# Attention in a macaron block: row maxima from blocks of 64 queries of two heads, zeros on q's side instead of k's, k placed by three transfers, maxima split one step sooner

## The chip, the cores and the metric

The kernel runs on one core of a Trainium2 chip. A core has five engines that run side by side, each through its own queue: TensorE (PE) multiplies matrices, VectorE (DVE) and ScalarE (ACT) read its results, GpSimd (POOL) works on SBUF alone, SyncE (SP) issues transfers. Sixteen DMA engines carry these out. The metric is the device time of one execution in microseconds; lower is better.

## The reference

The reference applies three residual blocks to 32 sequences of 256 tokens of 128 features: a routed feed-forward block, an attention block, and the feed-forward block once more. Only the attention matters here:

```python
qkv = sn_dense(batch, W_qkv, u_qkv, sigma_qkv)          # x @ (sigma_param / sigma * W)
q, k, v = jnp.split(qkv, 3, axis=-1)                    # 16 heads of 8 features each
att = jnp.einsum('bhqd,bhkd->bhqk', q, k) * hd ** (-0.5)
att = jnp.where(causal[None, None] == 0, big_neg, att)
att = jax.nn.softmax(att, axis=-1)
x = jnp.einsum('bhqk,bhkd->bhqd', att, v)
x = sn_dense(x.transpose(0, 2, 1, 3).reshape(b, n, d), W_proj, u_proj, sigma_proj)
```

All of it is single precision. The input of the block is the layer norm of the residual stream, and the block's result is added to that stream.

## The kernel before

The program runs in stages: a preamble (weights, masks, constants), token statistics, a route and an expert stage, the attention (function `attention`), and a route and an expert stage again. A barrier of all engines stands between two stages.

The attention works through the 32 sequences (batches) one per turn, and a turn has `NP` = 12 steps, counted by u. All engines run the same turn function, each with its own share, and meet on semaphores. A turn b works on several batches at once: it lays out batch b+3 (transposes, q, k, v), takes the row maxima of batches b+1 and b+2, computes exponentials and the product with v for batch b, and projects batch b-1. The offset of a batch is o in the code. Four turns stand ahead of the loop and some behind it.

**q and k as bf16 rows.** Scores have to be exact to single precision, so q and k are each cut into three bf16 parts (`part`, six slices of 256 tokens). Six products of parts are summed, so a head of 8 features takes 48 rows of the array, and the two heads of a pair stack to `ROWS` = 96 rows. There are 8 pairs. Rows 96 to 127 hold the negated maximum (itself in three bf16 parts) on q's side (`qs`) and a selector on k's side (`kb`).

The way from `part` to these rows leads through DRAM. ACT makes the first and the middle parts (steps 2 and 4), POOL the last (step 5, L1082, semaphore `part_done`). SP waits for it, writes `part` to the DRAM tensor `qkd` with two transfers (L1025), waits until both have landed, and reads it back with twelve (L1032 and L1033): for each of the two heads three of k and three of q. The k tensor has room for both heads, and each head's rows hold zeros where the other head's keys stand, so that one product gives both heads' scores.

**Maxima.** For each batch the twelve tiles of `scores_by_query` go into two PSUM banks (`pp`) in turn: four tiles of two pairs for the first 128 queries (L1174, then the causal mask added by a product with the identity, L1176), and eight tiles of one pair for the last 128 queries against 256 keys (L1179, L1181). DVE takes each tile's maxima (L1328) into `mx`, and a bank is used again when that is done. `QUERY_TILES` says in which step which tile comes: tiles 0 to 6 of a batch in steps 5 to 11 of one turn, tiles 7 to 11 in steps 0 to 4 of the next. POOL cuts the 32 maxima per query into three bf16 parts in step 5 (L1089 to L1096), PE transposes them in step 7 (L1266), ACT copies them and sends them into `qs` (L1150).

**Exponentials.** `scores_by_key` computes the scores again with keys on the partitions and the maximum already subtracted (L1194, L1198), ACT takes the exponential (L1113), POOL puts zeros above the diagonal (L1071), and PE multiplies by v four steps later (L1215).

**Order.** On PE a step is: the step's tile of `scores_by_query`, its tile of `scores_by_key`, a product with v if one is due, and the small products of the layout. On POOL it is: the mask of the step, then what else the step has; in step 5 that is L1082 and then the split. On SP a turn is: load of the batch b+4 (`xa`), load of `xr`, the writes and reads of q and k of batch b+3, and the write of finished rows.

## Time and profile before

| | us |
|---|---|
| Time before, median of 3 runs | 1388.43 (1385.75 to 1392.88) |
| Profiled execution | 1388.82 |
| its span in the trace | 1387.1 |

| Engine | busy us over the span | share |
|---|---|---|
| PE | 1040.0 | 75% |
| DVE | 774.2 | 56% |
| POOL | 677.1 | 49% |
| ACT | 539.1 | 39% |

The shares are means over stages with different limits, so they say little about any one of them. The page divides the span into 40 equal slices of 34.7 us; the attention fills slices 13 to 30. A row of the timeline has its start and its duration in us, the engine, the line, the operation, what is written and what is read; in brackets stands how long the engine was idle before it and what it waited for. "SPq" is the queue from which SP issues transfers: the duration there is that of the issue, not of the transfer.

### The profile page before, as it was taken

The numbers are of one execution on the slowest core, as the hardware profiler recorded it, in microseconds if no ns is written. First come the engines' busy times: TensorE is split into PE (matmuls) and PEld (weight loads), VectorE is DVE, ScalarE is ACT, GpSimd is POOL, SyncE is SP. The second block draws the span as 40 slices with busy tenths as digits, with TensorE's granted clock in tenths as the row PEclk, the third lists the DMA queues.
The fourth block names the chain that finished last, engine by engine and source line by source line (L and its number), as shares of the span: only waits on it lengthen the run. The fifth ranks groups of instructions, "written<-read, shape, count | busy, mean of one in ns | idle before, by whom it ended". The sixth has DMA issues, their size and how long they took to land. (4 is left out here: it accounts for less than half of the span.)

```text
span 1387.1 us, 31774 instructions
## 1 busy us (share of the span) xinstructions
PE 1040.0 (75%) x8556; PEld 775.3 (56%) x8557; DVE 774.2 (56%) x2209; ACT 539.1 (39%) x1142; POOL 677.1 (49%) x1121
## 2 busy tenths in 40 slices
PE   3478539988871688888888888888885925998883
PEld 2476328877760245555555555555543714887773
DVE  4676873333322567767777777777644694333321
ACT  0124203333221366555555555555551502333321
POOL 3450027777674145545555555555551004777765
PEclk9558759999995599999999999999995956999997
DMA  4440001111120333233333333333300001111112
GB/s 138 119 129 0 0 12 45 43 44 44 43 42 14 87 85 91 83 95 93 92 92 92 92 92 92 92 92 92 90 18 9 0 0 30 44 45 44 43 44 29
DMA packets 115796, 84.37 MB, mean 61 GB/s; under 512 B 13763, under 2 KB 105979, under 8 KB 115750
## 3 DMA queue, kind: packets, MB, share of 16 engines
q1 hardware_dynamic: 95846, 59.48, 15.8%
q0 software_dynamic: 9728, 19.23, 5.7%
q10 hardware_dynamic: 10176, 5.11, 1.3%
q8 instruction: 21, 0.34, 0.1%
q14 instruction: 25, 0.20, 0.1%
HBM read 53.32 MB, written 30.67 MB: 61 GB/s over the span
## 5 line engine op out<-in xcount | busy, mean ns | idle before, releaser
L1328 DVE TENSOR_REDUCE at_mx<-at_pp 128x2 f32<-128x512 f32 (+1 forms) x384 | 261.3, 688 | 151.7 <-PE at_pp L1176 86.3
L1071 POOL TENSOR_SCALAR_AFFINE_SELECT at_pt<-at_pt 128x256 f32<-128x256 f32 (+1 forms) x384 | 183.1, 485 | 244.8 <-ACT at_pt L1113 243.8
L1113 ACT ACTIVATE at_pt<-at_pm 128x512 f32<-128x512 f32 x384 | 224.5, 597 | 156.3 <-PE at_pm L1194 110.9
L775 POOL DMA_INDIRECT e_x<-rows,e_gi x160 | 158.1, 988 | 52.4 <-issue 47.9
L877 DVE TENSOR_SCALAR e_xn<-e_x 128x128 f32<-128x128 f32 x150 | 53.4, 356 | 224.7 <-DMA e_x<-rows,e_gi 182.1
L854 PE MATMUL e_ps_y<-w,e_ht 128*128 x1152 | 161.0, 283 | 0.0
L845 PEld LDWEIGHTS e_ps_h<-e_xnt,e_w1own 128*128 128x128 f32 x1168 | 157.7, 196 | 4.5
L845 PE MATMUL e_ps_h<-e_xnt,e_w1own 128*128 128x128 f32 x1168 | 157.0, 278 | 0.0
L816 ACT ACTIVATE e_ht<-e_ps_h 128x512 f32<-128x512 f32 x146 | 87.2, 598 | 162.8 <-PE e_ps_h L845 162.8
L854 PEld LDWEIGHTS e_ps_y<-w,e_ht 128*128 128x128 f32 x1152 | 141.1, 193 | 1.8
L811 ACT ACTIVATE e_xnt<-e_ps_x 128x128 f32<-128x128 f32 x148 | 41.1, 277 | 222.2 <-PE e_ps_x L836 222.2
L1179 PE MATMUL at_pp<-at_kb,at_qs 96*128 96x512 bf16 x256 | 100.4, 392 | 27.0 <-DVE at_mx L1328 25.4
L1215 PE MATMUL at_po<-at_pt,at_vp 128*32 128x256 f32 (+1 forms) x2048 | 111.1, 335 | 0.0
L1194 PE MATMUL at_pm<-at_qs,at_kb 128*128 128x256 bf16 x512 | 98.1, 273 | 0.4 <-ACT at_pt L1113 0.3
L779 POOL COPY e_gi<-gidx 128x4 int32<-128x4 int32 x4 | 0.6, 185 | 194.5 <-POOLq L59 194.5
L798 POOL DMA_INDIRECT out_dram<-e_y,e_si x72 | 74.2, 1030 | 37.7 <-issue 26.0
L798 POOL DMA_INDIRECT x<-e_y,e_si x72 | 73.8, 1025 | 36.9 <-issue 28.5
L836 PE MATMUL e_ps_x<-ident,e_xn 128*128 128x128 f32 x148 | 46.9, 317 | 47.5 <-DVE e_xn L877 41.0
L1215 PEld LDWEIGHTS at_po<-at_pt,at_vp 128*32 128x32 f32 x2048 | 53.8, 110 | 49.8 <-issue 22.3
L888 DVE SCALAR_TENSOR_TENSOR e_y<-e_ps_y,e_x 128x128 f32<-128x128 f32 x144 | 41.3, 287 | 64.1 <-PE e_ps_y L854 63.9
L654 DVE SCALAR_TENSOR_TENSOR r_beats<-r_ps_b,r_amax,tie 128x256 f32<-128x256 f32 x128 | 56.9, 482 | 33.6 <-PE r_ps_b L595 33.6
L1174 PE MATMUL at_pp<-at_kb,at_qs 96*128 96x256 bf16 x256 | 53.1, 291 | 28.3 <-DMA at_qs<-at_qkd 28.3
(269 smaller groups left out, 1961.3 us busy)
## 6 DMA issues: line engine op xcount, KB each, us to landing
at_qkd<-at_part SPq DMA_DIRECT2D x64, 192.0 KB, 3.0
at_kb<-at_qkd SPq DMA_DIRECT2D x64, 96.0 KB
at_qs<-at_qkd SPq DMA_DIRECT2D x64, 96.0 KB
rows<-ts_x ACTq DMA_DIRECT2D x16, 264.0 KB, 2.8
rows<-at_x SPq DMA_DIRECT2D x32, 132.0 KB, 2.2
ts_x<-in_x_dram SPq DMA_DIRECT2D x16, 256.0 KB, 3.2
at_xa<-x SPq DMA_DIRECT2D x32, 128.0 KB, 2.6
at_kb<-at_qkd SPq DMA_DIRECT2D x64, 64.0 KB
```

The source lines that it names most:

```text
L654: v.scalar_tensor_tensor(beats[j][:, :], ps_b[k][:, j, :], amax[:, ds(b * TPB + j, 1)], c.tie[:, j, :], ALU.subtract, ALU.is_gt, accum_out ...
L775: pool.indirect_dma_start(x_row[k][:, :], None, rows, bass.IndirectOffsetOnAxis(ap=gi[k // HU][:, k % HU:k % HU + 1], axis=0)).then_inc(x_ ...
L798: pool.indirect_dma_start(y_dram, bass.IndirectOffsetOnAxis(ap=si[h][:, k % HU:k % HU + 1], axis=0), y_row[k][:, :], None, bounds_check=T ...
L816: a.activation(hid_t[k][:, :, :], ps_h[k][:, :, :], ACT.Gelu).then_inc(gelu, 1)
L845: last = te.matmul(ps_h[k][:, f, :], w1_own[s][:, f * P:(f + 1) * P], xn_t[k][:, :], start=False, stop=(f == FC - 1), skip_group_check=True)
L854: last = te.matmul(ps_y[k][:, :], hid_t[k][:, f, :], c.w2[:, ds(e, 1), f, :].rearrange("p a d -> p (a d)"), start=False, stop=(f == FC - 1))
L1071: g.affine_select(out=tile, in_=tile, compare_op=ALU.is_ge, fill=0.0, base=0, pattern=[[0, n], [1, P]], channel_multiplier=-1).then_inc(ma ...
L1113: a.activation(pt[u % RING][:, :], pm[u % 2], ACT.Exp, scale=SCALE).then_inc(exped, 1)
L1179: te.matmul(out, qs[s][0:ROWS, v - 4, P:S], kb[s][0:ROWS, v - 4, :, :].rearrange("p r q -> p (r q)"), start=True, stop=False, skip_group_c ...
L1194: last = te.matmul(out[:, i * S:(i + 1) * S], kb[s][:, g + 2 * w + i, r, 0:P], qs[s][:, g + 2 * w + i, :], start=True, stop=True)
L1215: last = te.matmul(out[32 * j:32 * j + 32, (half + 1) * S - cols:(half + 1) * S], values[:, w // 2, at:at + 32], src[:, i * cols:(i + 1) * ...
L1328: v.tensor_reduce(out, src, axis=AX.X, op=ALU.max).then_inc(maxed, 1)
```

## The change

**Blocks of 64 queries.** The maxima of a batch now come from four blocks of 64 queries. For block i only the first 64(i+1) keys are multiplied. A product has the two heads of a pair side by side in its 128 output partitions, 64 queries each. There are eleven tiles: one with all 8 pairs (block 0, 64 keys), two with 4 pairs (block 1, 128 keys), four with 2 pairs (block 2, 192 keys) and four with 2 pairs (block 3, 256 keys). Step 4 has no tile.

**Zeros on q's side.** `qs` now has, for each pair, 4 blocks of 128 columns: 64 queries of one head, then 64 of the other, with zeros in the other head's rows. `kb` has lost its dimension of heads: each pair's keys stand once, for both heads. Since the heads now lie on partitions side by side, the weights of q and k are laid out in another order in the preamble, the masks get patterns of 64 queries, and the products with v read their exponentials in four runs of 64.

**Transfers.** q's parts go to a DRAM tensor `qd` that has room for the zeros, with one transfer per head in runs of 64 bf16 values, k's parts to `kd` with one transfer. Nine transfers read them back: six of 16 partitions for q and three (48, 32 and 16 partitions) for k. The zeros of `qd` are written once, at the start of the attention, from a cleared `qs`, and SP waits for them.

**The split.** POOL cuts the maxima in step 4 rather than 5. PE transposes them in four pieces of 24 rows rather than two of 48.

**The start.** The fill of `kb` by ACT and its clearing by DVE in the first turns are gone; DVE clears one `qs` and fills `kb`'s spare rows at the very start, and POOL's clear of `qs`'s spare rows covers twice the columns.

```diff
-        QUERY_TILES = [[(1, 7)], [(1, 8)], [(1, 9)], [(1, 10)], [(1, 11)], [(2, 0)],
+        QUERY_TILES = [[(1, 7)], [(1, 8)], [(1, 9)], [(1, 10)], [], [(2, 0)],
                        [(2, 1)], [(2, 2)], [(2, 3)], [(2, 4)], [(2, 5)], [(2, 6)]]
+        QUERY_BLOCK = [(2, 0), (3, 0), (2, 1), (3, 1), (2, 2), (2, 3), (3, 2), (3, 3), (1, 0), (1, 1), (0, 0)]
+        PAIRS = [8, 4, 2, 2]
+        NV = len(QUERY_BLOCK)
...
-        qs = [sb(f"qs{k}", [P, HP, S], BF16) for k in range(NQ)]
-        kb = [sb(f"kb{k}", [P, HP, 2, S], BF16) for k in range(NQ)]
+        qs = [sb(f"qs{k}", [P, HP, 4, 2 * QB], BF16) for k in range(NQ)]
+        kb = [sb(f"kb{k}", [P, HP, S], BF16) for k in range(NQ)]
...
             sp.wait_ge(zeroed, NZ)
+            sp.wait_ge(ready, 1)
+            for h in range(2):
+                sp.dma_start(qd[h].rearrange("(a g) t n -> a g (t n)", g=HP), qs[0][0:48, :, :, :].rearrange("p g i w -> p (g i w)")).then_inc(blank, 16)
+            sp.wait_ge(blank, 32)
...
                     for r in range(2):
-                        sp.dma_start(qkd[h][6 * 64 * r:6 * 64 * (r + 1), :].rearrange("(t w) n -> w t n", t=6),
-                                     part[h][64 * r:64 * r + 64, :, :]).then_inc(part_out[h], 16)
-                    wait(sp, part_out[h], dma_count(n, 2, 2)(h))
-                    src = qkd[h].rearrange("(a g) n -> a g n", g=HP)
-                    for r in range(2):
-                        for row, size in ((0, 24), (24, 16), (40, 8)):
-                            to, q0, k0 = 48 * r + row, 48 * r, 48 * (r + 1) - size
-                            sp.dma_start(kb[q][to:to + size, :, r, :], src[k0:k0 + size, :, :]).then_inc(qk_in[q], 16)
-                            sp.dma_start(qs[q][to:to + size, :, :], src[q0:q0 + size, :, :]).then_inc(qk_in[q], 16)
+                        own = slice(64 * r, 64 * r + 64)
+                        sp.dma_start(qd[h][own, :, :].rearrange("w t (i z n) -> w (t i) z n", i=4, z=2)[:, :, r, :],
+                                     part[h][own, 0:3, :].rearrange("p t (i n) -> p (t i) n", i=4)).then_inc(part_out[h], 16)
+                    sp.dma_start(kd[h].rearrange("(t w) n -> w t n", t=3), part[h][:, 3:6, :]).then_inc(part_out[h], 16)
+                    wait(sp, part_out[h], dma_count(n, 2, 3)(h))
+                    k_from = kd[h].rearrange("(a g) n -> a g n", g=HP)
+                    for to, size in ((0, 48), (48, 32), (80, 16)):
+                        for t in range(size // 16):
+                            sp.dma_start(qs[q][to + 16 * t:to + 16 * t + 16, :, :, :].rearrange("p g i w -> p g (i w)"),
+                                         qd[h][:, t, :].rearrange("(a g) n -> a g n", g=HP)).then_inc(qk_in[q], 16)
+                        sp.dma_start(kb[q][to:to + size, :, :], k_from[48 - size:48, :, :]).then_inc(qk_in[q], 16)
...
-                    if u == 5 and has(1):
+                    if u == 4 and has(1):
...
+                    i, at = QUERY_BLOCK[v]
+                    pairs, keys = PAIRS[i], QB * (i + 1)
+                    for w in range(pairs):
+                        te.matmul(out[:, w * keys:(w + 1) * keys], qs[s][0:ROWS, pairs * at + w, i, :],
+                                  kb[s][0:ROWS, pairs * at + w, 0:keys], start=(w == 0), stop=False, skip_group_check=True)
...
+            v.memset(qs[0][0:ROWS, :, :, :].bitcast(F32), 0.0).then_inc(ready, 1)
+            for k in range(NQ):
+                v.memset(kb[k][ROWS:P, :, :], 0.0).then_inc(wiped, 1)
+            dve.wait_ge(wiped, NQ)
+            for k in range(NQ):
+                v.memset(kb[k][ROWS:ROWS + 3, :, :], -1.0).then_inc(ready, 1)
```

How the order of instructions moves. In SP's queue, in the part of a turn that moves q and k, this stood before (sizes are partitions or rows by elements; the six reads shown come twice):

```order
L1025 DMA at_qkd<-at_part 64x6x256 x2
L1032 DMA at_kb<-at_qkd 24x8x256
L1033 DMA at_qs<-at_qkd 24x2048
L1032 DMA at_kb<-at_qkd 16x8x256
L1033 DMA at_qs<-at_qkd 16x2048
L1032 DMA at_kb<-at_qkd 8x8x256
L1033 DMA at_qs<-at_qkd 8x2048
```

In the same place there is now:

```order
L1041 DMA at_qd<-at_part 768x1x64 x2
L1043 DMA at_kd<-at_part 128x3x256
L1048 DMA at_qs<-at_qd 16x8x512 x3
L1050 DMA at_kb<-at_kd 48x2048
L1048 DMA at_qs<-at_qd 16x8x512 x2
L1050 DMA at_kb<-at_kd 32x2048
L1048 DMA at_qs<-at_qd 16x8x512
L1050 DMA at_kb<-at_kd 16x2048
```

Three writes stand where there were two, and nine reads where there were twelve, each to 16 partitions or a multiple of 16.

On POOL, from the mask of step 4 (tile `pt4`) to that of step 6 (`pt6`), this stood before:

```order
L1071 AFFINE_SELECT at_pt4<-at_pt4 128x2x128
L1071 AFFINE_SELECT at_pt5<-at_pt5 128x512
L1082 TENSOR_TENSOR at_part0<-at_rest0,at_part0 128x512
L1089 CAST at_mp0<-at_mx0 128x2x16
L1091 TENSOR_TENSOR at_nr0<-at_mx0,at_mp0 128x32
L1094 CAST at_mp0<-at_nr0 128x2x16
L1096 TENSOR_TENSOR at_mp0<-at_nr0,at_mp0 128x2x16
L1071 AFFINE_SELECT at_pt6<-at_pt6 128x2x128
```

Between the same two masks there is now:

```order
L1087 AFFINE_SELECT at_pt4<-at_pt4 128x256
L1094 CAST at_mp0<-at_mx0 128x4x8
L1096 TENSOR_TENSOR at_nr0<-at_mx0,at_mp0 128x32
L1099 CAST at_mp0<-at_nr0 128x4x8
L1101 TENSOR_TENSOR at_mp0<-at_nr0,at_mp0 128x4x8
L1087 AFFINE_SELECT at_pt5<-at_pt5 128x512
L1111 TENSOR_TENSOR at_part0<-at_rest0,at_part0 128x512
L1087 AFFINE_SELECT at_pt6<-at_pt6 128x256
```

The four operations of the split have moved ahead of the mask of step 5 and of the last part of q and k (L1082, now L1111).

## Rows read from the trace of the kernel before

**Rows 1.** Busy time by engine in one turn (us, count), granted clock, DMA share, GB/s.

```profile
712.87:730.25 17.38, 14.89 (x152) 9.78 (x152) 12.79 (x32) 10.31 (x22) 9.41 (x21) 1.00 0.34 92
```

**Rows 2.** Waits, 520 to 1000 us: who for whom, us in total, times, longest.

```profile
PE at_mi L1266 <- POOL at_mp L1096: 25.5, 25, 1.0
...
PE at_pp L1179 <- DVE at_mx L1328: 21.1, 26, 0.9
PE at_pp L1174 <- DMA at_qs<-at_qkd: 20.2, 27, 2.3
```

**Rows 3.** Waits of SP's queue, the same stretch.

```profile
SPq L1018 <- POOL at_part L1082: 95.6, 27, 4.4
```

**Rows 4.** Timeline of SP's queue over one turn: start, duration of the issue.

```profile
712.87 1.32 SPq L1025 DMA_DIRECT2D at_qkd<-at_part  x2
716.55 0.84 SPq L1032 DMA_DIRECT2D at_kb<-at_qkd  x1
717.45 0.53 SPq L1033 DMA_DIRECT2D at_qs<-at_qkd  x1
718.02 0.61 SPq L1032 DMA_DIRECT2D at_kb<-at_qkd  x1
718.68 0.60 SPq L1033 DMA_DIRECT2D at_qs<-at_qkd  x1
...
723.96 0.47 SPq L1033 DMA_DIRECT2D at_qs<-at_qkd  x1
...
725.37 0.40 SPq L1011 DMA_DIRECT2D at_xa<-x  x1
...
730.25 1.30 SPq L1025 DMA_DIRECT2D at_qkd<-at_part  x2
```

**Rows 5.** Timeline of PE and POOL around steps 4 to 6 of a turn.

```profile
708.72 0.41 POOL L1071 TENSOR_SCALAR_AFFINE_SELECT at_pt<-at_pt 128x256 f32<-128x256 f32 x1 [1.41 <-ACT at_pt L1113]
709.12 0.39 PE L1174 MATMUL at_pp<-at_kb,at_qs 96*128 96x256 bf16 x2 [0.75 <-DMA at_qs<-at_qkd]
...
709.57 0.38 PE L1198 MATMUL at_pm<-at_qs,at_kb 128*128 128x128 bf16 x4
...
710.75 0.64 POOL L1071 TENSOR_SCALAR_AFFINE_SELECT at_pt<-at_pt 128x512 f32<-128x512 f32 x1 [1.62 <-ACT at_pt L1113]
711.35 1.16 POOL L1082 TENSOR_TENSOR at_part<-at_rest,at_part 128x512 bf16<-128x512 f32 x1
712.46 0.21 POOL L1089 CAST at_mp<-at_mx 128x32 bf16<-128x32 f32 x1
...
713.64 0.77 POOL L1071 TENSOR_SCALAR_AFFINE_SELECT at_pt<-at_pt 128x256 f32<-128x256 f32 x2
...
726.52 0.39 PE L1174 MATMUL at_pp<-at_kb,at_qs 96*128 96x256 bf16 x2 [0.68 <-DMA at_qs<-at_qkd]
```

**Rows 6.** DMA queue: packets, MB, share of 16 engines; 714 to 716.4, then 43 to 60 us.

```profile
q1 hardware_dynamic: 800, 0.39, 76.9%
...
q1 hardware_dynamic: 3168, 1.57, 32.2%
```

**Rows 7.** The page's costliest group of DVE.

```profile
L1328 DVE TENSOR_REDUCE at_mx<-at_pp 128x2 f32<-128x512 f32 (+1 forms) x384 | 261.3, 688 | 151.7 <-PE at_pp L1176 86.3
```

**Rows 8.** Timeline of the attention's first microseconds.

```profile
429.30 7.03 POOL L1046 MEMSET at_qs<- 32x2048 bf16 x4 [8.36 <-POOLq L59]
...
439.50 0.88 SPq L1011 DMA_DIRECT2D at_xa<-x  x2
...
450.93 3.61 ACT L1156 ACTIVATE at_kb<-at_sel 32x4096 bf16<-32x4096 f32 x1
```

**Rows 9.** Timeline of POOL in the preamble: two masks of other shapes.

```profile
6.27 0.64 POOL L192 TENSOR_SCALAR_AFFINE_SELECT chunk<-chunk 128x512 bf16<-128x512 bf16 x1
...
7.11 0.62 POOL L197 TENSOR_SCALAR_AFFINE_SELECT tie<-tie 128x512 f32<-128x512 f32 x1
```

More of the change, by code:

```diff
@@ L1184, in scores_by_key @@
                 def scores_by_key(u):
                     s, out, quad, w = k, pm[u % 2], u // 3, u % 3
-                    g, r = 4 * (quad // 2), quad % 2
                     if u == 0:
                         wait(pe, m_in[s], dma_count(b, NQ)(s))
-                        if isinstance(b, int) and b < NQ:
-                            pe.wait_ge(selected, b + 2)
                     wait(pe, exped, b * NP + (u - 1))
                     if w < 2:
+                        last = te.matmul(out, kb[s][:, 2 * quad + w, 0:P], qs[s][:, 2 * quad + w, :, :].rearrange("p i w -> p (i w)"),
+                                         start=True, stop=True)
+                    else:
@@ L1193, in scores_by_key @@
                         for i in range(2):
-                            last = te.matmul(out[:, i * S:(i + 1) * S], kb[s][:, g + 2 * w + i, r, 0:P], qs[s][:, g + 2 * w + i, :],
-                                             start=True, stop=True)
-                    else:
-                        for j in range(4):
-                            last = te.matmul(out[:, j * P:(j + 1) * P], kb[s][:, g + j, r, P:S],
-                                             qs[s][:, g + j, P:S], start=True, stop=True)
+                            last = te.matmul(out[:, i * S:(i + 1) * S], kb[s][:, 2 * quad + i, P:S],
+                                             qs[s][:, 2 * quad + i, 2:4, :].rearrange("p i w -> p (i w)"), start=True, stop=True)
@@ L1209, in times_v @@
                     for w in range(3):
-                        src = pt[3 * quad + w]
-                        for i in range(2 if w < 2 else 4):
-                            j = 2 * w + i if w < 2 else i
-                            cols = S if w < 2 else P
-                            at = 32 * (8 * half + 2 * j + r) - 16 * r
-                            last = te.matmul(out[32 * j:32 * j + 32, (half + 1) * S - cols:(half + 1) * S],
-                                             values[:, w // 2, at:at + 32], src[:, i * cols:(i + 1) * cols],
-                                             start=(w < 2 and r == 0), stop=(w == 2 and r == 1), skip_group_check=True)
+                        blocks = 4 if w < 2 else 2
+                        src = pt[3 * quad + w][:, :].rearrange("p (e i r q) -> p e r i q", i=blocks, r=2, q=QB)
+                        for e in range(1 if w < 2 else 2):
+                            for r in range(2):
+                                j = 2 * (w if w < 2 else e) + r
+                                at = 32 * (8 * half + 2 * j + sub) - 16 * sub
+                                last = te.matmul(out[32 * j:32 * j + 32, (half + 1) * S - QB * blocks:(half + 1) * S],
+                                                 values[:, w // 2, at:at + 32], src[:, e, r, :, :],
+                                                 start=(w < 2 and sub == 0), stop=(w == 2 and sub == 1), skip_group_check=True)
                     last.then_inc(pv_done, 1)
```

138 lines of the change are left out of this document (63 added, 75 removed).

## Prediction

> **What bounds the kernel now.** I read the slices of the page first: the change touches only the attention stage (some 430 to 1055 us) and a few short operations ahead of it. The chain of work that ended last lies in the second expert stage and never gets back to the attention, so it says nothing here. The attention runs 32 batches in turns of twelve steps, one turn per batch, and one turn takes 17.38 us [rows 1]. In it PE is busy for 14.89 us at a granted clock of 1.00, its upper level of 2.4 GHz, DVE 12.79, ACT 10.31 and POOL 9.41 [rows 1]: nobody is full, but PE is nearest. So I looked at what PE waits for. Its idle 2.5 us per turn are three waits, each met in nearly every one of the 27 turns between 520 and 1000 us: 1.0 us for the split of the maxima (L1266, POOL), 0.8 us for the maxima themselves (L1179, DVE), 0.75 us for the transfers of q and k (L1174) [rows 2].
>
> The reader should not add these up. Which one sets the turn shows in the queue of SP, which is a ring. SP writes the bf16 parts of q and k to DRAM, waits until they are there, reads them back in twelve transfers, and PE's first score product of the next batch waits for the last of them. That product stands in step 5 ahead of the scores by key of step 5; these lead through the exponential and POOL's mask to POOL's last part of q and k (L1082), and for that SP waits before it writes the next batch: 95.6 us over 27 turns, 3.5 each [rows 3]. Length of the ring: from the writes at 712.87 to the first read at 716.55, 3.68 us; the twelve reads up to 724.43, 7.88; from there until PE starts at 726.52, 2.09; from PE's start to the next write (709.12 to 712.87 one turn earlier) 3.75. Sum 17.40, against 17.38 from write to write [rows 4, 5]. There is no slack in it: **the ring of transfers sets the turn**. PE's other two waits lie inside a turn that the ring stretches anyway.
>
> **The change, part by part.** First the parts off the ring.
>
> *Maxima.* Causal blocks of 64 queries need 640 key columns per pair of heads instead of 768. DVE's twelve reductions of 512 elements at 688 ns [rows 7] become seven of 512 and four of 384, in proportion 83%: -1.4 us of 8.3. On PE the score and mask columns fall from 10,240 to 7,168 per batch. 1,024 columns take 0.45 us (709.12 to 709.57) [rows 5], 0.44 ns each. The eight products of only 64 columns have no row; I count them as 128 columns each, so PE saves 2,560 columns, 1.1 us. Scores by key keep their columns in half as many instructions; four small transposes instead of two cost PE 0.1. All of this shortens engines that wait for the ring: by itself nothing, except the piece inside the ring below.
>
> *The split a step sooner.* Its last maximum now comes in step 3. POOL has 1.62 us idle ahead of the mask of step 5 at 710.75, and the split takes 1.2 us (712.46 to 713.64) [rows 5]: it fits in that gap. Queued behind it are that mask and L1082, which SP waits for, so cover lost would be up to 0.3 us on the ring; I take 0. PE's 1.0 us at L1266 goes, and what is late next is again the wait at L1174, which should grow. POOL's masks get patterns of three and four dimensions over as many elements. Two rows of 256 cost 0.62, four of 128 cost 0.64 [rows 9], so shorter rows cost next to nothing.
>
> Now the ring.
>
> *Writes.* Two transfers become three: the two q halves go in pieces of 128 bytes (768 each) so as to leave room for the other head's zeros, k goes in 384 pieces of 512. Before, 768 pieces of 512 bytes were written. In that stretch 800 packets take 76.9% of 16 DMA engines for 2.4 us, 37 ns each [rows 6]. So 3.68 us is 1.3 until data flow, 48 pieces per DMA engine at 37 ns (1.78), and 0.6 until SP goes on. Afterwards: 1.3 + 96 pieces of price c + 24 x 0.037 + 0.6. No row shows a 128-byte write to DRAM. If only bytes counted, c would be 9 ns; then issuing three transfers binds and the step lasts 4.1 us, +0.4. If a small piece cost as much as a large one, c would be 37: 6.35 us, +2.7. I take the middle, **23 ns**: 5.0 us, **+1.3**.
>
> The Trainium skill speaks against this part: its page "DMA: Bandwidth & Descriptors", section Specifications, wants transfers of at least 512 B for line rate and says that below this the DMA does a read-modify-write. No row here shows that; what it would do is the second rival.
>
> *Reads.* Twelve become nine: six for q (16 partitions, 1 KB runs) and three for k. The new q pieces are shaped most like the present 16-row k piece, in short runs on one side (0.66 from start to start at 718.02), the new k pieces like the plain 16-row q piece (0.60 in the queue) [rows 4]. Taken at 0.65: 5.85 for 7.88, **-2.0**. At the price of the 24-row k piece, 0.90, it would be +0.2; at the 0.40 of a lone load plus 0.05 it would be -3.8 [rows 4].
>
> *Landing.* q now comes with its zeros, 768 KB rather than 384 KB per batch. The DMA engines are busy for 0.34 of the turn [rows 1], so there is room; I take +0.2 (0 to 0.6).
>
> *PE inside the ring.* The first score tile and its mask fall from 1,024 columns to 512: -0.2.
>
> Ring: +1.3 - 2.0 + 0.2 - 0.2 = **-0.7 us per turn**, 30 turns: -21 us.
>
> *Once only.* POOL's four memsets of the spare rows of q double in length: 7.03 us [rows 8] become 14. Then SP, before its first load, waits for two transfers of zeros (768 KB, at the 37 ns per 512 bytes above 3.5 us on 16 DMA engines, less as the runs are longer, I take 3.2; 1.3 until data flow and 0.6 after): 5.1. Queued behind that wait are the first loads of x, and every engine waits for those: 12 us in full view. Against it: ACT's fills of k (3.61 us each, one of which holds up the next transpose's copy) [rows 8] and DVE's clears go, estimated at -4 over the first three turns; the last turns have no reads and run at PE's pace, -3. DVE's new memsets run beside POOL's. The short operations of the preamble lie ahead of a wait for the weights. Sum **+5**, from +1 to +12.
>
> Total: 1388.8 (the profiled execution, span and what lies around it) - 21 + 5 = **1373**. That execution is 0.4 us above the median, so the same number stands for the median.
>
> **The rivals.**
> 1. *The small writes cost more than a middle price; slower.* Mechanism: each 128-byte piece costs DRAM a read of its surroundings and a write. A 512-byte load costs 28 ns (32.2% of 16 engines for 17 us over 3,168 packets) [rows 6], with the write's 37 that is 65 ns: the step lasts 9.0 us, +5.3, the turn gains 3.3, and the time is 1388.8 + 99 + 5 = 1493. It decides early: with everything else as above, the gain is gone at 28 ns and the kernel is slower by over 0.5% from 31 ns on. For it: no row of small writes, and the skill's rule above is exactly this. Against it: loads and writes of 512 bytes run near 300 GB/s, and the pieces of a DMA engine follow each other in DRAM. Chance 0.17.
> 2. *Reads as dear as the worst row.* Nine at 0.90: turn +1.5, 1388.8 + 45 + 5 = 1439. Against it: that row is of 24 partitions, none of the new ones is. Chance 0.05.
> 3. *Write and read cancel.* c at 26 to 30, or reads at 0.70 each: the turn stays within -0.4 and 0, that is 1382 to 1394, some 1388. Chance 0.21.
> 4. *The ring is not the bound, or it shrinks under PE's work.* PE then needs 14.89 - 1.1 + 0.1 and its 0.8 of waits for DVE, 14.7 us: -2.7 per turn, 1313. It needs reads at 0.45 and pieces near 9 ns. Had the split bounded the turn instead, it would be -1.0 - 1.1, 1331. Against both: a DMA wait at L1174 in all 27 turns and a ring that sums up to the turn. Chance 0.10 together.
>
> **How the numbers follow.** The forecast, turn shorter by 0.5 to 1.9 us, has 0.47. A measurement of this kernel can tell some 0.5% (7 us) from no change. Faster: forecast and rival 4, 0.57; within 0.5%: rival 3, 0.21; slower: rivals 1 and 2, 0.22. The range leaves out rival 4 and the dear half of rivals 1 and 2: from 1343 (a turn shorter by 1.7) to 1405 (a turn longer by 0.4).
>
> **What would show it.** In the profile after: turns of 16.7 us; three writes and then 5.0 us until the first read; nine reads in 5.9 us; the wait at the first score product grown from 0.75 to about 1.5 us in each turn, while PE's wait for the split is gone and SP still waits for POOL; DVE's maxima at 6.9 us per batch; the first load of x some 12 us later. The forecast is wrong if the step from write to read lasts over 5.7 us (rival 1), if nine reads take over 6.6 us (rivals 2 and 3), or if the wait at L1174 is gone (rival 4).

## The result

| | us | ratio to before |
|---|---|---|
| Before, median of 8 runs | 1388.35 | |
| After, median of 8 runs | 1454.83 (1452.26 to 1456.92) | 1.0475, interval 1.0459 to 1.0492 |

The changed kernel is 4.75% slower, 66 us. The forecast was 1373 and faster; the time lies outside its range too.

### The profile page after: what moved, and what is told of

Its sections match the earlier page's. It is cut to its first block and busy times, and to the rows that moved or that the text cites. A ratio compares the mean times of both kernels' runs of the same rounds, so it can differ in the third digit from the quotient of the medians.

```text
span 1452.9 us, 31851 instructions
## 1 busy us (share of the span) xinstructions
PE 1041.7 (72%) x8588; PEld 778.2 (54%) x8589; DVE 747.2 (51%) x2187; ACT 530.6 (37%) x1138; POOL 693.8 (48%) x1120
## 5 line engine op out<-in xcount | busy, mean ns | idle before, releaser
L1333 DVE TENSOR_REDUCE at_mx<-at_pp 128x2 f32<-128x512 f32 (+3 forms) x352 | 220.3, 637 | 227.2 <-PE at_pp L1188 226.0
L1087 POOL TENSOR_SCALAR_AFFINE_SELECT at_pt<-at_pt 128x256 f32<-128x256 f32 (+1 forms) x384 | 191.9, 509 | 291.8 <-ACT at_pt L1129 288.6
L1186 PE MATMUL at_pp<-at_kb,at_qs 96*128 96x192 bf16 (+3 forms) x1024 | 144.4, 252 | 124.4 <-DMA at_kb<-at_kd 105.3
L1186 PEld LDWEIGHTS at_pp<-at_kb,at_qs 96*128 96x128 bf16 x1024 | 71.7, 102 | 173.0 <-issue 92.6
L1219 PE MATMUL at_po<-at_pt,at_vp 128*32 128x256 f32 (+1 forms) x2048 | 123.2, 363 | 0.0
L1197 PE MATMUL at_pm<-at_qs,at_kb 128*128 128x512 bf16 x256 | 107.0, 419 | 1.0 <-DMA at_qs<-at_mt 0.4
L1219 PEld LDWEIGHTS at_po<-at_pt,at_vp 128*32 128x32 f32 x2048 | 57.2, 118 | 73.3 <-issue 36.3
L1188 PE MATMUL at_pp<-mask,identb 128*128 128x128 bf16 (+2 forms) x352 | 93.3, 265 | 0.0
```

What stands on the lines that cost most here:

```text
L1087: g.affine_select(out=tile, in_=tile, compare_op=ALU.is_ge, fill=0.0, base=0, pattern=steps, channel_multiplier=-1).then_inc(masked, 1)
L1186: te.matmul(out[:, w * keys:(w + 1) * keys], qs[s][0:ROWS, pairs * at + w, i, :], kb[s][0:ROWS, pairs * at + w, 0:keys], start=(w == 0), s ...
L1188: te.matmul(out[:, 0:pairs * keys].rearrange("p (g q) -> p g q", q=keys)[:, :, QB * i:keys], c.identb[:, :], c.mask[:, 0:pairs, :], start= ...
L1197: last = te.matmul(out, kb[s][:, 2 * quad + w, 0:P], qs[s][:, 2 * quad + w, :, :].rearrange("p i w -> p (i w)"), start=True, stop=True)
L1219: last = te.matmul(out[32 * j:32 * j + 32, (half + 1) * S - QB * blocks:(half + 1) * S], values[:, w // 2, at:at + 32], src[:, e, r, :, :] ...
L1333: v.tensor_reduce(out, src, axis=AX.X, op=ALU.max).then_inc(maxed, 1)
```

## The profile after, and where the time went

The attention still runs in turns set by the ring of transfers (SP writes q and k, reads them back, PE starts on them, and what PE computes leads to the next write). Stretches of the changed kernel: us, busy time and count of PE, PEld, DVE, ACT and POOL, granted clock, DMA share, GB/s. The first row answers to [rows 1], the second is the turn after it.

```profile
710.51:729.49 18.98, 15.16 (x173) 10.12 (x166) 12.53 (x33) 11.13 (x23) 9.95 (x21) 1.00 0.68 105
729.49:749.34 19.85, 14.34 (x143) 9.28 (x141) 10.95 (x28) 9.85 (x20) 9.66 (x21) 0.88 0.66 101
```

A turn was 17.38 us and is 18.98 or 19.85. Over many turns this is read from the row of the line that writes q: count of issues, issue time (shortest/median/longest, ns), and first and last of them. Two make a turn, so 27 pairs before lie 26 turns apart, 25 pairs after 24 turns: 17.5 us and 19.4 us. First before, then after:

```profile
L1025 SPq DMA_DIRECT2D at_qkd<-at_part x54: 609/632/654, 534.0 to 990.5; - x54
```

```profile
L1041 SPq DMA_DIRECT2D at_qd<-at_part x50: 543/606/864, 533.5 to 999.9; - x50
```

1.9 us in each of some 30 turns would be 57 us. Taken whole, the stretch from the first write of q to the last grew by 53.4 us (451.3 to 990.5 before, 464.7 to 1057.3 after), the first write comes 13.4 us later (the start, below), and behind the last one 1.0 us was won: together the 65.8 us by which the span grew. SP's queue in the first of the two turns, and the first score products of that turn and the next (in brackets: idle time, and for whom), answer to [rows 4, 5]:

```profile
710.51 1.24 SPq L1041 DMA_DIRECT2D at_qd<-at_part  x2
...
714.44 1.87 SPq L1048 DMA_DIRECT2D at_qs<-at_qd  x3
...
719.42 0.59 SPq L1050 DMA_DIRECT2D at_kb<-at_kd  x1
...
725.94 0.34 PE L1186 MATMUL at_pp<-at_kb,at_qs 96*128 96x192 bf16 x2 [2.77 <-DMA at_kb<-at_kd]
729.49 1.25 SPq L1041 DMA_DIRECT2D at_qd<-at_part  x2
...
745.35 0.50 PE L1186 MATMUL at_pp<-at_kb,at_qs 96*128 96x192 bf16 x2 [4.64 <-DMA at_kb<-at_kd]
```

| Piece of the ring, us | before | predicted | after |
|---|---|---|---|
| first write to first read | 3.68 | 5.0 | 3.93 (710.51 to 714.44) |
| first read to end of the last issue | 7.88 | 5.9 | 5.57 (714.44 to 720.01) |
| from there to PE's start | 2.09 | 2.3 | **5.93** (720.01 to 725.94) |
| PE's start to the next write | 3.75 | 3.55 | 3.55 (725.94 to 729.49) |
| sum | 17.40 | 16.7 | 18.98 |

Three pieces came out at the forecast or better. The landing took all of it and more. The turn shown is like the others: between 500 and 1000 us the four pieces have means of 3.83, 7.84, 2.03 and 3.79 us before and 4.10, 5.63, 5.92 and 3.77 after. That they add up to the turn proves nothing, for each begins where the one ahead of it ends; what speaks for the ring is that in each of 25 turns PE waits for the reads and SP, with the next write, for POOL behind PE (who for whom, us in total, times, longest; 520 to 1000 us). [rows 2, 3] had 20.2 and 95.6 us there:

```profile
PE at_pp L1186 <- DMA at_kb<-at_kd: 78.2, 25, 4.8
...
SPq L1035 <- POOL at_part L1111: 185.6, 25, 8.6
```

The DMA engines explain nothing by their share alone. Here is the reads' stretch of before, then that of after in pieces (columns as in the first fence):

```profile
717.90:724.40 6.50, 5.69 (x61) 3.58 (x60) 5.53 (x13) 4.24 (x9) 3.70 (x9) 1.00 0.37 111
```

```profile
716.40:720.00 3.60, 3.17 (x37) 2.29 (x37) 3.32 (x7) 2.30 (x5) 2.71 (x6) 1.00 0.97 135
720.00:722.00 2.00, 2.00 (x30) 1.06 (x29) 1.16 (x3) 1.46 (x3) 0.68 (x1) 1.00 1.23 140
```

The DMA engines count as busy in full and yet move only 135 and 140 GB/s, while in [rows 6] 0.39 MB at 76.9% of 2.4 us make 211 GB/s for a full share. Something holds them up that counts as busy. What comes behind these reads in the queue is late too: median times from issue to landing (KB each, us) over 520 to 1000 us, for a load that the change does not touch, of before and of after.

```profile
at_xr<-x SPq DMA_DIRECT2D x27, 128.0 KB, 2.5
```

```profile
at_xr<-x SPq DMA_DIRECT2D x25, 128.0 KB, 5.2
```

A second cost hangs on the first. In the second of the two turns PE idled 4.64 us ahead of its first score product. The clock it was granted is 0.89 over the stretch that holds the idle time and 0.50, the lower level of 1.2 GHz, in the stretch behind it, where PE is busy throughout:

```profile
740.00:746.00 6.00, 1.36 (x11) 1.07 (x10) 0.01 (x1) 1.75 (x4) 1.27 (x5) 0.89 1.03 146
746.00:749.30 3.30, 3.30 (x26) 2.02 (x24) 1.93 (x4) 1.47 (x3) 2.03 (x3) 0.50 0.00 0
```

From PE's start to the next write it takes 3.99 us there (745.35 to 749.34) against 3.55 in the turn without the drop. Over 540 to 1000 us the mean granted clock is 0.90, where it was 0.99 before.

The start answers to [rows 8]: POOL's clears doubled, the zeros follow them, and the first load of x leaves at 453.21 instead of 439.50.

```profile
429.86 13.86 POOL L1063 MEMSET at_qs<- 32x4096 bf16 x4 [8.48 <-POOLq L60]
446.89 0.81 SPq L1022 DMA_DIRECT2D at_qd<-at_qs  x2
453.21 0.91 SPq L1028 DMA_DIRECT2D at_xa<-x  x2
```

DVE's maxima went as forecast: 220.3 us over 32 batches, 6.9 each, but nothing waited for them. The row answers to [rows 7]:

```profile
L1333 DVE TENSOR_REDUCE at_mx<-at_pp 128x2 f32<-128x512 f32 (+3 forms) x352 | 220.3, 637 | 227.2 <-PE at_pp L1188 226.0
```

## The experiments

**Why do the reads land late?** My first theory (A): each of q's six reads goes to 16 neighbouring partitions, and neighbours share a way into the memory. Its rivals: the doubled bytes (B), the pieces of 1 KB (C), sources 3 KB apart in DRAM (D).

### Every second partition

```diff
-                    for to, size in ((0, 48), (48, 32), (80, 16)):
+                    for to, size in ((0, 48), (1, 32), (65, 16)):
                         for t in range(size // 16):
-                            sp.dma_start(qs[q][to + 16 * t:to + 16 * t + 16, :, :, :]...
+                            at = to + 32 * t
+                            sp.dma_start(qs[q][at:min(at + 32, ROWS):2, :, :, :]...
-                        sp.dma_start(kb[q][to:to + size, :, :], k_from[48 - size:48, :, :])
+                        sp.dma_start(kb[q][to:min(to + 2 * size, ROWS):2, :, :], k_from[48 - size:48, :, :])
```

> The changed kernel with the same nine reads of q and k, the same bytes, the same pieces and the same sources, but with every second partition as the target instead of neighbouring ones (rows of the array are permuted alike for q and k, so the scores stay the same). In the changed kernel the first score product starts 11.5 us after the first read is issued and 5.9 us after the last, and 1152 KB move at about 110 GB/s meanwhile. Theory A, neighbouring partitions: a read's time is set by the fullest group of four neighbouring partitions, 32 KB for a q read, 16 KB for a k read; six and three of these make up the 10 us, so 1.3 us a q read, 0.65 a k read. With every second partition a q read puts 16 KB into a group: 6 x 0.65 + 3 x 0.65 = 5.9 us, hidden by the issue of 5.6; the wait from last issue to PE falls from 5.9 to 2.1 to 2.7 us, a turn from 19.2 to some 15.7 us, the time from 1455 to 1340 to 1360. Theory B, the bytes of the zeros: same bytes, so 5.9 us and 1455 stay. Theory C, pieces of 1 KB, and D, sources 3 KB apart: same as B, 1455.

Measured: 1358.06 us, ratio to before 0.9761 (0.973 to 0.9792). Nothing but the target partitions differs from the changed kernel, and 97 us are gone.

```profile
706.53 1.26 SPq L1041 DMA_DIRECT2D at_qd<-at_part  x2
...
710.97 1.88 SPq L1049 DMA_DIRECT2D at_qs<-at_qd  x3
...
716.09 0.60 SPq L1051 DMA_DIRECT2D at_kb<-at_kd  x1
...
719.23 0.34 PE L1187 MATMUL at_pp<-at_kb,at_qs 96*128 96x192 bf16 x2 [1.50 <-DMA at_kb<-at_kd]
```

From the end of the last issue (716.69) to PE it takes 2.5 us instead of 5.9; the turn is 16.25 (next write at 722.78). Between 500 and 1000 us the means are 2.2 and 16.15. The same bytes now move at 225 GB/s with a DMA share of 0.97:

```profile
715.00:717.00 2.00, 1.94 (x31) 1.21 (x30) 1.29 (x2) 1.20 (x2) 1.06 (x2) 1.00 0.97 225
```

The granted clock over 540 to 1000 us is 0.99 again. So the target partitions are the cause, as theory A has it; B, C and D, which expected no change, fall as the main cause. B keeps a part: the reads of before went to neighbours too, with 4 KB in each partition, and q's zeros made that 8. By the rule found below the two multiply; this run undoes the first, and no run of this kernel undoes the second alone.

### Long runs for q, and six reads instead of nine

```diff
+                    q_from = qd[h].rearrange("w t n -> (w t n)").rearrange("(a n) -> a n", a=48)
...
-                                         qd[h][:, t, :].rearrange("(a g) n -> a g n", g=HP))...
+                                         q_from[16 * t:16 * t + 16, :])...
```

> The changed kernel with q read in neighbouring 8 KB of the DRAM tensor per partition instead of eight pieces of 1 KB that stand 3 KB apart; targets, bytes and number of reads stay. The values land in other places, so the scores are those of a mixed-up q. Theory A (neighbouring partitions): nothing changes, 5.9 us from the last issue to the first score product, time 1440 to 1460. Theory C (pieces of 1 KB) or D (distance of the sources): the wait falls to 2 to 3 us, the time to 1340 to 1370. Theory B (bytes): as A.

Measured: 1432.72 us, one run. PE starts 10.5 us after the first read (706.22 to 716.74; the middle one of 26 turns has 10.6) instead of 11.5. So pieces and distance together are worth some 1 us, far from the 1340 to 1370 that C and D expected; A's own 1440 to 1460 was somewhat too high. The issue of such a read is shorter: three take 1.27 instead of 1.87.

```profile
706.22 1.27 SPq L1049 DMA_DIRECT2D at_qs<-at_qd  x3
...
716.74 0.34 PE L1187 MATMUL at_pp<-at_kb,at_qs 96*128 96x192 bf16 x2 [1.54 <-DMA at_kb<-at_kd]
```

The next kernel takes the same long runs in three reads of 48, 32 and 16 neighbouring partitions:

```diff
-                        for t in range(size // 16):
-                            sp.dma_start(qs[q][to + 16 * t:to + 16 * t + 16, :, :, :]..., q_from[16 * t:16 * t + 16, :])...
+                        sp.dma_start(qs[q][to:to + size, :, :, :]..., q_from[0:size, :])...
```

> As the run with long runs (q mixed up), but q goes in three reads of 48, 32 and 16 neighbouring partitions with 8 KB each instead of six of 16: six reads in all, same bytes. Theory A: a group of four neighbouring partitions still gets 32 KB per read, but there are three such reads, not six: 3 x 1.3 + 3 x 0.65 = 5.9 us of data against 3.7 us of issue; first score product 7 to 8 us after the first read instead of 11.5, a turn of some 15.5 us, time 1340 to 1355. Theory B (bytes): data still take 10 us, 11.5 us from the first read to PE, 1455.

Measured: 1397.44 us, one run. In the turn shown PE starts 9.0 us after the first read, in the middle one of 26 turns 9.5. That is better, as A expects and B does not, but A had said 7 to 8 us and 1340 to 1355. Neighbourhood in fours was not the whole rule.

```profile
712.03 0.34 SPq L1048 DMA_DIRECT2D at_qs<-at_qd  x1
...
721.02 0.34 PE L1185 MATMUL at_pp<-at_kb,at_qs 96*128 96x192 bf16 x2 [0.24 <-DMA at_kb<-at_kd]
```

### The price by itself, twice

Ahead of the attention's first zeros, groups of three loads of x into three buffers of q, each group waited for:

```diff
+            groups = [lambda k: (flat[k][0:16, :], rows8[16 * k:16 * k + 16, :]),
+                      lambda k: (flat[k][0:64:4, :], rows8[16 * k:16 * k + 16, :]),
...
+            for j, group in enumerate(groups):
+                for k in (1, 2, 3):
+                    to, src = group(k)
+                    sp.dma_start(to, src).then_inc(lone, 16)
+                sp.wait_ge(lone, 48 * (j + 1))
```

> The changed kernel with seven groups of three loads of x into the buffers of q ahead of the first zeros, each group waited for before the next: the price by itself. All loads of the first five groups have 128 KB. Groups in order: 16 neighbouring partitions of 8 KB; 16 partitions, every fourth; 16 partitions, every sixth; 64 neighbouring partitions of 2 KB; 16 neighbouring partitions in pieces of 1 KB that stand 3 KB apart; 32 neighbouring partitions of 4 KB; 48 neighbouring partitions of 8 KB (384 KB). Theory A (the fullest group of four neighbouring partitions): data of three loads take 3.9 us in group 1, 1.0 in groups 2 and 4, 1.0 to 2 in group 3, 3.9 in group 5, 2.0 in group 6, 3.9 in group 7; around it 2 us from issue to landing, and the issue of three takes 1.5 at least, so groups 1, 5 and 7 last some 6 us and groups 2, 3 and 4 some 3.5. Theory B (bytes alone): groups 1 to 6 alike, 3.5 us, group 7 three times as many data, 5.5. Theory C (pieces of 1 KB) and D (distance): only group 5 is longer. The time is longer than the changed kernel's by the sum, some 35 us.

The run took 1495.39 us, 40.6 more than the changed kernel (some 35 expected). SP's queue; each row is the start of a group, the last the end of the seventh:

```profile
452.36 0.81 SPq L1036 DMA_DIRECT2D at_qs<-x  x2
...
457.42 1.85 SPq L1036 DMA_DIRECT2D at_qs<-x  x3
461.40 1.17 SPq L1036 DMA_DIRECT2D at_qs<-x  x2
...
465.23 1.14 SPq L1036 DMA_DIRECT2D at_qs<-x  x2
...
469.23 1.28 SPq L1036 DMA_DIRECT2D at_qs<-x  x2
...
475.14 1.26 SPq L1036 DMA_DIRECT2D at_qs<-x  x3
478.73 1.24 SPq L1036 DMA_DIRECT2D at_qs<-x  x3
488.74 0.78 SPq L1039 DMA_DIRECT2D at_qd<-at_qs  x2
```

The first six groups have the same bytes and do not last alike (5.06 for 16 neighbours, 3.98 for every fourth), so B falls here too. Pieces of 1 KB add something of their own: 5.91 us against 5.06 in single runs, so C or D has a share here as in the run with long runs. But 48 neighbours last 10.0 us where A says 5 to 6. The 48 are those in which partitions 32 apart occur. So I replaced A by A2: a way serves four neighbours and the four that stand 32 off within the same half of the partitions. The second kernel of this kind puts that to the test with 64 partitions from 0 and 64 from 32:

```diff
+            groups = [lambda k: (flat[k][0:64, :], rows8[64 * k:64 * k + 64, :]),
+                      lambda k: (flat[k][32:96, :], rows8[64 * k:64 * k + 64, :]),
...
```

> The changed kernel with six groups of three loads of x into the buffers of q ahead of the first zeros, 8 KB per partition, each group waited for before the next: 64 partitions from 0; 64 partitions from 32; 32 from 0; 48 from 0; 48, every second from 0 to 94; 48 from 48. In the first run of this kind 16 neighbouring partitions lasted 5.06 us from the first issue to the next group's (384 KB), 48 neighbours 10.0 (1152 KB), where a theory of four neighbours alone gave both the same time. Theory A2: partitions that stand 32 apart within the first 64, or within the last 64, share a way into the memory with their three neighbours, and each way takes 8 KB in 0.3 us: the fullest way gets 64 KB per load in groups 1 and 4, 32 KB in groups 2, 3, 5 and 6, so data take 7.2 us in groups 1 and 4, 3.6 in the others, around them 1.5 to 2; what all ways together take (some 300 GB/s, 384 KB in 1.3 us, 512 KB in 1.7) makes group 2 5.2. So 9, 7, 5.2, 9 to 10, 5.5, 5.5 us in order. Theory A1 (four neighbours alone): 32 KB everywhere, groups 3 to 6 alike, 5.3, groups 1 and 2 alike, 6.8. Theory B (bytes at 110 to 130 GB/s into q's buffers): groups 1 and 2 13, group 3 7, groups 4 to 6 alike, 10.

```profile
446.68 1.84 SPq L1033 DMA_DIRECT2D at_qs<-x  x3
...
456.39 1.20 SPq L1033 DMA_DIRECT2D at_qs<-x  x2
...
463.30 0.82 SPq L1033 DMA_DIRECT2D at_qs<-x  x2
...
469.00 1.24 SPq L1033 DMA_DIRECT2D at_qs<-x  x3
...
478.82 1.15 SPq L1033 DMA_DIRECT2D at_qs<-x  x2
...
485.13 1.25 SPq L1033 DMA_DIRECT2D at_qs<-x  x3
...
491.72 0.78 SPq L1036 DMA_DIRECT2D at_qd<-at_qs  x2
```

All thirteen groups, in order of what A2 puts into the fullest way (a way's partitions in the load times the KB of one partition):

| Load | KB per load | KB into the fullest way | three loads, us |
|---|---|---|---|
| 32 from 0, 4 KB | 128 | 16 | 3.59 |
| 16, every sixth, 8 KB | 128 | 16 | 3.83 |
| 16, every fourth, 8 KB | 128 | 16 | 3.98 |
| 64 from 0, 2 KB | 128 | 16 | 4.00 |
| 16 from 0, 8 KB | 128 | 32 | 5.06 |
| 32 from 0, 8 KB | 256 | 32 | 5.70 |
| 16 from 0, eight pieces of 1 KB | 128 | 32 | 5.91 |
| 48, every second, 8 KB | 384 | 32 | 6.31 |
| 48 from 48, 8 KB | 384 | 32 | 6.59 |
| 64 from 32, 8 KB | 512 | 32 | 6.91 |
| 64 from 0, 8 KB | 512 | 64 | 9.71 |
| 48 from 0, 8 KB | 384 | 64 | 9.82, 10.01 |

The fullest way splits the list into its three levels without an overlap. The bytes do not: 512 KB from partition 32 on take 6.9 us, 384 KB from partition 0 on take 9.8. Within a level the times still differ, most with 32 KB (5.06 to 6.91), where more bytes and smaller pieces take longer. A2 had expected 9, 7, 5.2, 9 to 10, 5.5 and 5.5 for the six groups of the second kernel, the last two 0.8 and 1.1 too short; A1 is out by the first pair. The second kernel took 1503.51 us. The Trainium skill has this rule: its page "SBUF — State Buffer", section "Door 1: The DMA port swizzle", says that transfers reach the memory over 16 ports, that four neighbouring partitions share one, that 32 more stays on the same port and 64 more changes it. The pairs above agree (64 from 0 against 64 from 32: 9.71 and 6.91 us; 48 from 0 against 48 from 48: 9.82 and 6.59). For 64 more alone there is one load only: every second of 96 partitions would have 48 KB in its fullest way if partitions 64 apart shared one, and its 6.31 us are those of 32 KB.

An estimate from these rows is 0.3 us for 8 KB into a way (three loads of 32 KB: 5.06 less 1.5 around them; the two pairs just named make it 0.23 and 0.27). The reads of the kernels go to different ways in turn, so the sum below takes them one after another, each with its own fullest way, and adds 1.7 us until data flow. It is held against the middle one of the turns between 500 and 1000 us, from the first read to PE's start:

| Kernel | KB, fullest way of each read, added | estimate, us | measured, us |
|---|---|---|---|
| changed | 256 (six times 32 for q; 32, 16, 16 for k) | 11.3 | 11.4 |
| long runs | 256 | 11.3 | 10.6 |
| six reads | 192 | 8.9 | 9.5 |
| every second partition | 136 | 6.8 | 8.0 |

So it is good to about a microsecond and has the order right. Every second partition takes longer than the estimate; the issue of its nine reads (5.7) and a landing as before (2.0) would make 7.7. Before, each of twelve reads put 16 KB into a way, 0.6 us by the estimate, just what its issue took, 0.47 to 0.84 [rows 4]: it was hidden by the issue of the next.

### The short pieces of q's writes

```diff
-                        sp.dma_start(qd[h][own, :, :].rearrange("w t (i z n) -> w (t i) z n", i=4, z=2)[:, :, r, :],
-                                     part[h][own, 0:3, :].rearrange("p t (i n) -> p (t i) n", i=4))...
+                        sp.dma_start(qd[h][own, :, 0:S], part[h][own, 0:3, :])...
```

> The kernel with every second partition as the target, with q written to DRAM in pieces of 512 bytes instead of 128 (the tokens of a head stand next to each other, so the scores are those of a mixed-up q; same bytes, same number of transfers). There the first read is issued 4.4 us after the first write. Rival 1 of the prediction (a small piece is dear): the step falls by 1.5 us or more, to under 3. If a small piece costs by its bytes: under 0.3 us less, 4.1 to 4.5, and the time stays within 1350 to 1362. If the pieces have a price in between, the step is 3.7 and a turn 0.7 shorter, 1337.

Measured: 1349.8 us, one run, and the step from write to read 4.09 us (below) instead of 4.44; between 500 and 1000 us the means are 4.07 and 4.48. So 1536 pieces of 128 bytes cost some 0.35 to 0.4 us more than 384 of 512 with the same bytes: a small piece is paid by its bytes, nearly. The first rival is out. The mean turn falls with the step, from 16.15 to 15.85 us, as a ring that sets the turn would have it.

```profile
702.90 1.22 SPq L1041 DMA_DIRECT2D at_qd<-at_part  x2
...
706.99 1.88 SPq L1048 DMA_DIRECT2D at_qs<-at_qd  x3
```

### The split a step later again

```diff
-                    if u == 4 and has(1):
+                    if u == 5 and has(1):
                         n, q = b + 1, (k + 1) % 2
                         wait(pool, maxed, (n + 1) * NV)
```

> The changed kernel with one part undone: POOL cuts the maxima in step 5 again, behind the last part of q and k. The prediction counted the move at nothing. If it is worth nothing there either, since the ring of transfers sets a turn of 19 us: 1450 to 1458. If the split ahead of the last part holds that part up (it is queued behind the split, and the writes wait for it): 0.3 us less per turn, 1445. If step 5 brings back PE's wait of 1.0 us for the split on the path that sets the turn: 1475 to 1485.

Measured: 1456.74 us, ratio 1.0473 (1.0447 to 1.05), the changed kernel's own. PE waits for the split again, but only in 8 of the turns, and its wait for the transfers shrinks by about as much: from 78.2 to 67.9 us. Worth nothing, as counted.

```profile
PE at_pp L1186 <- DMA at_kb<-at_kd: 67.9, 25, 4.2
...
PE at_mi L1270 <- POOL at_mp L1112: 9.2, 8, 1.4
```

### A shorter start

On top of every second partition:

```diff
-                g.memset(qs[k][ROWS:P, :, :, :], 0.0).then_inc(zeroed, 1)
+                g.memset(qs[k][ROWS:P, :, :, :].bitcast(F32), 0.0).then_inc(zeroed, 1)
...
-            sp.wait_ge(zeroed, NZ)
             sp.wait_ge(ready, 1)
             for h in range(2):
                 sp.dma_start(qd[h]...).then_inc(blank, 16)
+            sp.wait_ge(zeroed, NZ)
             sp.wait_ge(blank, 32)
```

> The kernel with every second partition as the target (1358 us), with a shorter start: POOL clears the spare rows of q as 32-bit zeros (2048 instead of 4096 elements per partition), and SP writes the zeros to DRAM before it waits for POOL's clears, so that they lie beside these. In the changed kernel POOL's clears took 13.86 us and the zeros 6.3, and the first load of x was issued at 453.21 instead of 439.50. Theory (both are on the path of the start in full): the load comes at 439.5 to 441, the time falls by 11 to 14 us to 1344 to 1347. Rival (POOL's clear costs by bytes, not by elements, or the zeros' transfer outlasts the clears): only 6 us, 1352.

Measured: 1346.84 us, ratio 0.9689 (0.9665 to 0.9713), 11.2 us less. From POOL's first clear to the first load of x it takes 10.2 us (433.21 to 443.40), as before the change, and not 23.4. So the longer clears and the zeros cost some 11 to 13 us, near the 12 that the prediction had for them before it took 7 off again.

```profile
433.21 7.03 POOL L1064 MEMSET at_qs<- 32x2048 f32 x4 [8.48 <-POOLq L60]
...
435.49 0.81 SPq L1021 DMA_DIRECT2D at_qd<-at_qs  x2
...
443.40 0.91 SPq L1028 DMA_DIRECT2D at_xa<-x  x2
```

### What bounds it then

In this kernel SP still issues nine reads in 5.7 us and PE still waits 1.2 us a turn for them (32.3 us in 26 turns). So k's three reads go to ACT's queue:

```diff
+                    if u == 0 and has(2):
+                        n, q, h = b + 2, (k + 2) % NQ, k % 2
+                        wait(act, part_out[h], dma_count(n, 2, 3)(h))
+                        k_from = kd[h].rearrange("(a g) n -> a g n", g=HP)
+                        for to, size in ((0, 48), (1, 32), (65, 16)):
+                            act.dma_start(kb[q][to:min(to + 2 * size, ROWS):2, :, :], k_from[48 - size:48, :, :])...
```

> The kernel with every second partition and the early zeros (1346.8 us), with k's three reads issued by ACT's queue (after the exponential of step 0, behind a wait for the writes) instead of SP's. It tells whether SP's issue of nine reads is still in the ring there: nine of them take 5.7 us from first to last, PE starts 8.3 us after the first, a turn lasts 16.1 us and PE's wait at the first score product is 1.3 us in each. Theory (ring still the bound, issue in it): six reads take 3.8 us, data 5 to 6 us from the first read, PE starts some 6.5 us after it, PE's wait goes, a turn is bound by PE at 15.0 to 15.4, time 1312 to 1325. Rival (ACT is late: it issues k's reads only when its exponential allows and holds the next ones up by 1.8 us): a turn of 16 to 16.6, 1345 to 1362. Rival (the data, not the issue, last those 8.3 us): no change, 1347.

Measured: 1344.80 us, ratio 0.9651 (0.9625 to 0.9677), the same as without this edit within a run's spread. In the middle turn PE starts 7.9 us after the first read, as it did without the edit, although SP has now issued q's reads after 3.8 us and ACT k's after 3.5: the issue was not what lasted.

```profile
715.27 3.80 SPq L1048 DMA_DIRECT2D at_qs<-at_qd  x6
716.86 1.86 ACTq L1137 DMA_DIRECT2D at_kb<-at_kd  x3
...
723.11 0.34 PE L1191 MATMUL at_pp<-at_kb,at_qs 96*128 96x192 bf16 x2 [0.79 <-DMA at_qs<-at_qd]
```

That the data last, at 215 to 258 GB/s between 717 and 723 us, fits; what holds them to that pace was not found. The rows and the loads of x are issued only behind both (SP's next issue is at 719.27).

Last, every sixth partition: each read of q then reaches nearly all ways, and k goes in six reads on ACT's queue.

```diff
-                    for to, size in ((0, 48), (1, 32), (65, 16)):
-                        for t in range(size // 16):
-                            at = to + 32 * t
-                            sp.dma_start(qs[q][at:min(at + 32, ROWS):2, :, :, :]...
+                    for at, t in enumerate((0, 1, 2, 0, 1, 0)):
+                        sp.dma_start(qs[q][at:ROWS:6, :, :, :]...
...
+                    if u < 2 and has(2):
...
+                        for at, t in list(enumerate((0, 1, 2, 1, 2, 2)))[3 * u:3 * u + 3]:
+                            act.dma_start(kb[q][at:ROWS:6, :, :], k_from[t, :, :, :])...
```

> The kernel with k's reads on ACT's queue (1344.8 us), with every sixth partition as the target of a read instead of every second: each of six reads of q then spreads over all 96 rows, k goes in six reads of 16 partitions (three behind the exponential of step 0, three behind that of step 1). In the kernel before it 1152 KB came at 215 to 258 GB/s and PE started 8.6 us after the first read, 4.8 us after SP's last. Theory A2 (ways shared by four neighbours and the four that stand 32 off): every second partition puts a q read on 8 of 16 ways, every sixth on all, and the DMA engines whose way is free run ahead into the next read: data take 3.9 us at 300 GB/s to 4.5 instead of 5.1, PE starts 7 to 7.8 us after the first read, a turn of 15.0 to 15.4 us where PE and its waits for the maxima bind, 1315 to 1330. Rival (ACT's six issues, 3.7 us of its time, hold its exponentials up): 1345 to 1365. Rival (the data are bound by something common to both, 225 GB/s): 1340 to 1347.

Measured: 1370.56 us, ratio 0.9866 (0.9848 to 0.9884). That is slower than all three expectations had it; the rival of ACT's six issues comes nearest. PE's wait for the reads is down to 4.4 us in all over 460 us, in 8 turns (the kernel before it: 28.1, in 27); now ACT's next copies stand behind its issues, and DVE and PE behind ACT:

```profile
DVE at_rest L1345 <- ACT at_part L1143: 38.4, 26, 2.1
ACT at_x2t L1138 <- issue: 36.0, 27, 1.9
PE at_mi L1252 <- DVE at_rest L1345: 21.9, 26, 0.9
```

The wait moved from the data to the queue that issues them. Of all kernels run, the two near 1345 us are the fastest; they keep the change whole and beat the kernel before by some 3%.

## Why the prediction was wrong, step by step

- **The ring sets the turn: right, but its proof was none.** The prediction took the sum of 17.40 against 17.38 for a sign that there is no slack. Pieces that each begin where the last one ends add up to the turn whatever sets it. What shows the ring are the two runs that shorten one of its pieces: the landing 3.7 us shorter, the turn 3.3 shorter (19.41 to 16.15); the writes 0.4 shorter, the turn 0.3 shorter.
- **Landing +0.2, from 0 to 0.6: the step that failed.** It measured +3.8. The reason given, "The DMA engines are busy for 0.34 of the turn [rows 1], so there is room", took a share of time for room. Room is by way: the same bytes to other partitions land 0.2 later than before the change (means of 2.2 against 2.0), not 3.8. The shape of the reads was on the table ("six for q (16 partitions, 1 KB runs)"), but it was priced for the queue that issues and not for the memory that receives: a q read brings 32 KB to each of four ways where a read before brought 16.
- **Reads' issue -2.0: right** (-2.3), the nine reads take 0.54 to 0.62 each, but it won nothing. From the first read to PE's start it took 9.97 us before, was to take 8.2, and takes 11.50: the shorter issue only laid bare how long the data last.
- **Writes +1.3 at 23 ns per small piece: too high.** +0.25, and +0.7 in other turns, +0.3 in the mean; pieces of 128 bytes cost 0.35 to 0.4 us in all. The prediction's own lower bound, +0.4 if only bytes counted, was the nearer one. (Its "near 300 GB/s" holds for loads of 512 bytes alone; 37 ns for a write make 221. And the rival that it means under Writes is its first, not its second.) That first rival, which held most of the forecast's losing side, was the wrong mechanism: the kernel became slower with cheap small writes. The second rival (reads dear to issue) gave the nearest time, 1439, for a reason that did not occur; that is luck.
- **The split 0: right**, by the run that undoes it.
- **PE inside the ring -0.2: right at the full clock, lost at the lower.** Behind 4.64 us of idle time the granted clock was 0.50, and the piece took 0.4 more there than in the turn at the full clock; its mean is that of before, 3.77 against 3.79.
- **Once only +5, from +1 to +12: within its range.** What 30 turns of 1.9 us leave of the 66 is 9. POOL's clears doubled as said, 13.86 us, and the load came 13.7 us later (forecast 12). Of the 7 us set against that, 1.0 is won behind the last write (3 were forecast); what the fills that went gave back was not measured by itself.
- **The signs.** None of the three by which the forecast was to be known wrong occurred: write to read stayed under 5.7 us, the nine reads under 6.6, and PE's wait for the reads did not go but rose to 3.1 us a turn (78.2 over 25), twice the 1.5 expected. No rival and no sign had a price for the landing.
- **The sum.** With measured terms +0.25 - 2.3 + 3.8 - 0.2 = +1.6 for a turn at the full clock; with the means +0.3 - 2.2 + 3.9 - 0.0 = 1.9. Put the landing right, as with every second partition, and the turn is 16.15, below the 16.7 of the forecast, since the writes cost less than priced: 1388.8 - 40 + 11 = 1360 by the prediction's own sum, 1358 measured.

## What to carry to other kernels

Price a transfer at three places: the queue that issues it, the DMA engines, and the partitions that receive it. In this kernel reads to few neighbouring partitions with long rows were slow whatever the DMA share said (1455 us against 1358 with every second partition); where the rows of a contraction may stand in any order, it is worth spreading each transfer's targets, alike for both operands. And when a forecast shortens the issue of transfers, what the issue had hidden comes into view: ask how long the data last without it.

## What the runs showed of the hardware that I had not expected

- Partitions 32 apart within the first 64, or within the last 64, cost as if they were neighbours: 64 from 0 take 9.71 us, 64 from 32 take 6.91, same bytes.
- A DMA share near or over 1 is no sign of full use: 140 GB/s at 1.23 with neighbours, 225 GB/s at 0.97 with every second partition.
- Writes to DRAM in pieces of 128 bytes cost only 0.35 to 0.4 us more per 192 KB than in pieces of 512. The Trainium skill's page "DMA: Bandwidth & Descriptors", section Specifications, which the prediction weighed, says that below 512 B the DMA does a read-modify-write. The price that the first rival worked out for one, 65 ns a piece and 5.3 us a step, does not show here.
- A clear of 32-bit zeros takes half the time of 16-bit ones for the same bytes: 7.03 against 13.86 us for four, on POOL.
